# Second round of a software pipeline in an order of its own, and two weight pieces moved behind the token pieces in the small expert tile

**Trace summary.** The page is one execution under the profiler, slowest core; times in us unless marked ns, Lnnn a source line. Parts: engine busy times, 40 slices in busy tenths (PEclk is TensorE's granted clock), DMA queues, the critical chain, the costliest instruction groups (busy, mean ns, idle before and its releaser), DMA issues.

```text
span 1016.5 us, 17999 instructions
## 1 busy us (share of the span) xinstructions
PE 908.5 (89%) x5742; PEld 772.2 (76%) x5742; DVE 793.0 (78%) x2036; ACT 607.8 (60%) x1166; POOL 563.9 (55%) x463
## 2 busy tenths in 40 slices
PE   4789889788955789999999999999999999999995
PEld 3456556565644579989999989989989998998995
DVE  2799999999998576777877867777777777777773
ACT  2798888888884145555555545555555555555552
POOL 1104465677765616565755764665565576467533
PEclk9899899999995789999999999999999999999998
DMA  9643453555131305554645664465464565547532
GB/s 308 218 132 120 124 163 106 172 192 159 46 133 67 128 23 167 160 153 131 147 128 150 206 147 120 131 185 175 126 146 131 144 200 146 120 132 220 142 37 32
DMA packets 73267, 143.92 MB, mean 142 GB/s; under 512 B 9070, under 2 KB 62431, under 8 KB 69243
## 3 DMA queue, kind: packets, MB, share of 16 engines
q0 software_dynamic: 31136, 99.92, 36.7%
q1 hardware_dynamic: 42074, 43.30, 13.5%
HBM read 111.36 MB, written 31.83 MB: 141 GB/s over the span
## 4 chain that ended last, share of the span: by engine, by line
PE 58%; DVE 4%; issue 2%; ACT 1%; POOL 1%; DMA 0%; another core or an unknown queue 0%; DVEq 0%; ACTq 0%; POOLq 0%
PE hp L1520 29%; PE acc L1532 27%; PE xt L1507 2%; DVE wlo L1566 1%; ACT hid L1485 1%; DVE hhi L1796 1%; DVE ysum L1606 1%; DVE xlo L1570 1%; POOL out_rows L1445 0%; DMA out_rows<-yout,dest 0%; POOL out_rows L1453 0%; DVE hlo L1798 0%; ACT yout L1475 0%; ACT whi L1468 0%
## 5 line engine op out<-in xcount | busy, mean ns | idle before, releaser
L1485 ACT ACTIVATE hid<-hp,b 128x512 f32<-128x512 f32 (+1 forms) x248 | 158.9, 641 | 318.5 <-PE hp L1520 281.9
L1532 PE MATMUL acc<-whi,hhi 128*128 128x256 f32 x876 | 246.4, 281 | 0.8 <-issue 0.8
L1532 PE MATMUL acc<-whi,hlo 128*128 128x256 f32 x876 | 245.9, 281 | 0.4 <-issue 0.4
L1532 PE MATMUL acc<-wlo,hhi 128*128 128x256 f32 x876 | 245.8, 281 | 0.1
L1796 DVE CAST hhi<-hid 128x512 fp32r<-128x512 f32 (+1 forms) x240 | 101.1, 421 | 150.6 <-ACT hid L1485 140.4
L1520 PE MATMUL hp<-xhi,whi 128*128 128x512 f32 (+1 forms) x496 | 187.8, 379 | 18.7 <-ACT hid L1485 6.6
L1445 POOL DMA_INDIRECT out_rows<-yout,dest x108 | 179.6, 1663 | 44.6 <-issue 44.6
L165 POOL DMA_INDIRECT expert_lists<-tokens,slots x96 | 138.5, 1442 | 83.7 <-DVE slots L1078 55.1
L1520 PE MATMUL hp<-xhi,wlo 128*128 128x512 f32 (+1 forms) x496 | 184.0, 371 | 0.6 <-issue 0.5
L1520 PE MATMUL hp<-xlo,whi 128*128 128x512 f32 (+1 forms) x496 | 184.2, 371 | 0.0
L1532 PEld LDWEIGHTS acc<-wlo,hhi 128*128 128x128 f32 x876 | 165.9, 189 | 8.8 <-issue 0.5
(11 more groups left out here) (217 smaller groups left out, 1411.9 us busy)
## 6 DMA issues: line engine op xcount, KB each, us to landing
frames<-in_x SPq DMA_DIRECT2D x32, 512.0 KB
frames<-in_x SPq DMA_DIRECT2D x32, 256.0 KB
token_rows<-xs SPq DMA_DIRECT2D x16, 388.5 KB
out_rows<-h SPq DMA_DIRECT2D x16, 384.0 KB, 2.6
expert_lists<-setup SPq DMA_DIRECT2D x12, 280.0 KB
h<-token_rows,tile_tid POOLq DMA_INDIRECT x110
out_rows<-yout,dest POOLq DMA_INDIRECT x110
expert_lists<-tokens,slots POOLq DMA_INDIRECT x96
```

Of the source, the lines that this page charges most:

```text
L1485: act.activation(hid[:, c % 2, 0:j.r * P], hp[c % 2][:, 0:j.r * P], ACT.Relu, bias=b1[:, j.s, c:c + 1]).then_inc(hid_done, 1)
L1532: last = pe.matmul(acc_of(j, r), h_[:, c % 4, r * P:(r + 1) * P], w_[j.s][:, at:at + C], start=c == 0 and n == 0 and (r % 2 == 0 or j.last ...
```

**Timings so far.**

| | us |
|---|---|
| median of 3 runs | 1014.32 (1011.49 to 1016.56) |
| the profiled execution, its time | 1018.28 |
| its span | 1016.5 |
| TensorE matmul busy | 908.5 (89%) |
| VectorE busy | 793.0 (78%) |
| ScalarE busy | 607.8 (60%) |
| 200 to 250 us: VectorE, TensorE, ScalarE busy of 50.00 | 49.66, 44.16, 44.31 |
| 400 to 1016 us: TensorE, VectorE busy of 616.00 | 591.43, 456.51 |
| 400 to 1017 us: TensorE (line 1520) waits for `xlo`, 5 times in all | 5.5 |
| 400 to 1017 us: TensorE (line 1520) waits for `hid`, 7 times in all | 6.6 |

**Reference program.**

```python
y = swapaxes(x, 1, 2)                       # x: (32, 750, 256)
for _ in range(2):
    y = afb1d_low(y, h0)                    # 8-tap filter, stride 2
h = swapaxes(y, 1, 2)                       # (32, 192, 256)
xn = layernorm(h)
k, r = xn @ Wk.T, xn @ Wr.T; v = r
y = wkv_scan(-exp(time_decay), time_first, k, v)    # recurrence along the 192 steps
h = h + (sigmoid(r) * y) @ Wo.T
xn = layernorm(h)
logits = xn @ router_w + router_b
combine = softmax(top_2(logits)) as weights of 8 experts
for w1, b1, w2, b2, c in experts:           # 256 -> 1024 -> 256
    acc += (relu(xn @ w1 + b1) @ w2 + b2) * c
h = h + acc
```

**Patch.** Round 1 gets functions of its own on ScalarE, TensorE and VectorE. On TensorE the four projections of pair 0 stand ahead of the convolution of pair 1. On ScalarE the copies of the projections and the exponentials of pair 0's state stand ahead of the copy of pair 1's convolution. On VectorE the scan, the difference and the sum of weights of pair 0 stand ahead of the statistics of pair 1. GpSimd and the queue of loads keep their order. In the small tile, weight pieces 5 and 6 of the next tile go behind its second token piece: piece 5 at the end of chunk 6, pieces 6 and 7 in chunk 7.

```diff
-def rounds(body, drain):
+def rounds(body, drain, round_one=None):
...
     for i in range(PAIRS):
-        body(*pairs(i))
+        if i == 1 and round_one:
+            round_one(*pairs(i)[:2])
+        else:
+            body(*pairs(i))
...
+            def round_one(p0, p1):
+                kr(p1, 0)
+                kr(p1, 1)
+                kr(p1, 2)
+                kr(p1, 3)
+                sigmoid_exp(p1)
+                decays(p1)
+                now(p1)
+                hidden_in(p0)
+                log_sigmoid(p1)
+                root_1(p0)
+                norm_1(p0)
+                log_divisor(p1)
+                xnT_in(p0)
...
+            def round_one(p0, p1):
+                pe.wait_ge(loaded, 16 * 5)
+                for j in range(4):
+                    kr(p1, j)
+                conv(p0)
+                transpose_1(p0)
...
+            def round_one(p0, p1):
+                running_max(p1)
+                difference(p1)
+                sigmoid_divisor(p1)
+                weights_sum(p1)
+                for t in range(3):
+                    statistic_1(p0, t)
+                for t in range(3):
+                    mean_1(p0, t)
+                divisor(p1)
+                shift_1(p0)
+                value_now(p1)
+                log_sum(p1)
...
+SMALL_ORDER = [(0,), (1,), (2,), (3,), (4,), (), (), (6, 7)]
...
-                        w_low(n, c)
+                        if j.r == R:
+                            w_low(n, c)
+                        else:
+                            for k in SMALL_ORDER[c]:
+                                w_low(n, k)
...
                     if c in (5, 6) and n.exists():
                         x_low(n, c - 5)
+                        if j.r == RH and c == 6:
+                            w_low(n, 5)
```

More of the change, by code:

```diff
@@ L610, in drain @@
                     root_2(p2)
-            rounds(body, drain)
+            def round_one(p0, p1):
[12 more added lines that the diff above has]
+                xnT_in(p0)
+            rounds(body, drain, round_one)
         @block.tensor
```

**Estimate beforehand.** The prediction took VectorE to set the pace in the first stage and TensorE in the second. It summed 1014.3 + 6.4 (late round 2) - 1 (small tile) to about 1019.7 us, range 1014.5 to 1024.5.

**Effect.** New time over old: 1.0045, so close to no change.

Changed kernel 1022.1 us, kernel before 1017.95 us (medians of 37 runs each, taken in turn); the ratio is 1.0045, 95% interval 1.0026 to 1.0063. The change costs about 4.6 us (0.0045 x 1018). Single runs of one kernel spread by some 15 to 17 us, from 1008.79 to 1025.9 before and from 1013.37 to 1027.96 after. The profiled execution of the changed kernel happened to be a short one (1016.96 us), so the two profiles are compared by the places of single instructions and not by their spans.

The account below looks back on a forecast made before the run.

Parts of the forecast that it names:

- The sum for round 1: First stage: chain from pair 0's exponentials to pair 2's copy at 46.8 to 48.4 us, delaying later rounds 5.7 to 7.3.
- Projecting first frees the keys 3.7 us sooner: Round 1, TensorE: projecting pair 0 ahead of the convolution was to free its keys some 3.7 us sooner.
- The scan starts no sooner, since the seed waits for the zeroing stores: Round 1: scan needs the seed on GpSimd, released at 29.88 us by zeroing stores, so only clamps gain, about 0.7 us.
- From pair 1's copy to pair 2's convolution 5.9 us: Round 1: copy 0.8, statistics 1.4, pair 0's divisor 1.0, shift 0.2, normalisation 1.6, transposes 0.9, ending at 43.6 us.
- A late round 2 is not made good later: First stage: VectorE sets the pace, 49.66 of 50 us busy from 200 to 250 us, so no delay is recovered.
- The small tile: Second stage: token piece up to 1.4 us sooner, but the next hidden copy still holds TensorE; 1 us counted saved.
- 5.5 us of token waits: Second stage: five TensorE waits for token pieces at tile ends, 5.5 us in all; saving mostly becomes hidden-copy wait.

**Why the prediction was right.**

The forecast was 1019.7 us, 5.4 us over the 1014.3 known then, with chances of 0.54 for slower by over 0.5% and 0.38 for within 0.5%. Measured: 1022.1 against 1017.95 us, ratio 1.0045 (1.0026 to 1.0063). A loss was forecast and a loss of about its size came; the middle of the measurement lies a little under 0.5%, in the less likely of the two classes, and the interval reaches into both. The forecast started from a time of the kernel before that was 3.6 us under the one measured beside the change, which is why the changed kernel took 2.4 us more than forecast although the loss was smaller.

**The main cause, shown.** Round 2 opens later because pair 2's convolution stands in TensorE's order behind pair 1's transposes, and the new order makes these late: pair 1's hidden copy (ScalarE's copy of the pair's convolution) waits on ScalarE behind pair 0's exponentials (36.57 us instead of 25.83), then come statistics, normalisation and transposes. Pair 2's convolution began at 42.78 us instead of 34.29, and pair 2's hidden copy at 46.96 instead of 41.08; counted from pair 0's hidden copy, to allow for a first convolution of changing length, that is a delay of 5.92 us. With pair 2's convolution moved ahead of the transposes, and nothing else, the delay was 1.98 us, 3.20 us of the difference by the move and 0.74 by a sooner scan in that execution, and the kernel took 1018.48 us against 1018.29 before (ratio 0.9991, 0.9957 to 1.0026). With the new order of round 1 alone the delay was 5.66 us and the kernel took 1021.38 us against 1018.29; with the small tile's order alone the delay was 0.00.

**The sum for round 1 held.** It led from pair 0's exponentials over pair 1's copy, statistics, normalisation and transposes to pair 2's convolution, and put the end of the transposes at 43.6 us and pair 2's copy at 46.8 to 48.4. The convolution that follows the transposes started at 42.78 and the copy came at 46.96. Two smaller steps were wrong, and a third was too short; on the path they came to about a microsecond, in part against each other:

- *Projecting first frees the keys 3.7 us sooner.* They came 0.9 us sooner (copied by 28.20 instead of 29.08 us). The first projections took 5.45 us instead of 2.85, because TensorE's granted clock stood at 0.50 for most of them, the lower of its two levels (1.2 GHz). Before, the convolution that stood ahead of them began at that level (0.50 from 21 to 23 us), and the clock was at 1.00 from 24 us on, before the projections came at 25.71. The Trainium skill, page "TensorE: Matmul & The Clock Gate", Part 1, says that TensorE's default is the lower clock, that activity lifts it, and that the point of change moves from run to run; the trace agrees, with 5.45 us against 2.85 for the same eight matmuls, and 4.30 us in the execution with round 1's order alone.
- *The scan starts no sooner, since the seed waits for the zeroing stores.* It did wait for them, but they landed at 28.8 us instead of 29.9, so the scan came 1.06 us sooner. This is on the path: pair 1's copy started at 36.57 us, where the sum had 37.7. In the run with round 1's order alone the keys released the seed, the scan came another 1.59 us sooner (counted from pair 0's hidden copy), and pair 2's convolution started 1.58 us sooner; that its copy was only 0.26 us sooner is due to the convolution, which took 5.44 us instead of 4.12.
- *From pair 1's copy to pair 2's convolution 5.9 us.* It took 6.21, since the transposes ran at the lower clock (0.50; 1.54 us instead of the 0.88 of the kernel before).

The clock over the stretch of the first projections and of pair 2's convolution in the changed kernel (window, its length, busy times of TensorE, its weight loads, VectorE, ScalarE, GpSimd, granted clock, DMA share, GB/s):

```profile
24.00:25.00 1.00, 1.00 (x3) 0.42 (x2) 0.00 (x0) 0.00 (x0) 0.00 (x0) 0.50 1.08 392
...
29.00:30.00 1.00, 1.00 (x4) 0.38 (x2) 0.89 (x1) 0.49 (x1) 0.02 (x1) 1.00 1.10 349
...
43.00:44.00 1.00, 1.00 (x6) 0.55 (x6) 0.00 (x0) 0.38 (x1) 0.00 (x0) 0.50 0.00 0
...
45.00:46.00 1.00, 1.00 (x12) 0.69 (x10) 0.00 (x0) 0.00 (x0) 0.00 (x0) 1.00 0.00 0
```

**A late round 2 is not made good later: right in part.** The forecast took VectorE to set the pace of the first stage and so put the recovery at nothing. Of 5.92 us, 4.77 were left at the last pair's copy in the profiled execution of the change. In the three experiments that also opened round 2 late less was left: 3.16 of 5.66 us with round 1's order alone, 0.99 of 1.98 with the convolution moved ahead, 2.15 of 4.58 with pair 1's normalisation moved ahead. The kernel before had two rounds of 18.6 us between 92.9 and 130.1 us, at a mean clock of 0.91 and with VectorE busy for 34.71 of the 37.20 us; the change had one of 18.6 and one of 17.4, at 0.95. That is where most of the change's 1.15 us went; whether later starts bring fewer dips of the clock or these executions had fewer by chance is open.

**The small tile: the size came out, by luck, and where it comes from was not foreseen.** One microsecond was counted as left of 5.5 us of token waits, since ScalarE's first hidden copy of the next tile (the copy of its first matmuls' result) would hold TensorE anyway. That reasoning is what the trace shows inside the loop, where it left next to nothing: the two waits of one tile were 1.16 and 0.99 us before, 0.51 and 1.72 after, and the five small tiles from the second on took 92.55 and 92.41 us for the same stretch. The gain came from the first small tile alone, which stands outside the loop: 17.11 us without the new order, 15.86 to 15.90 with it, so 1.25 us. Its wait of 1.16 us was not among the 5.5 us that the forecast counted, as the profile puts it down to a weight piece. The kernel with the small tile's order alone took 1017.02 us against 1018.29, a ratio of 0.9983 (0.9957 to 1.0008).

That ScalarE is held by the turn of the loop is argued from the place only; no run took the loop away. At the end of that tile inside the loop, ScalarE's first hidden copy of the next tile began 3.1 us after the last matmul that it needed in the kernel before, and 3.8 us after it with the change; after the first small tile of the kernel before it was 0.2 us. Where the kernel before leaves the loop, after the loop's last small tile, it was 2.9 us too, so it is not only the turn back. The Trainium skill, page "Runtime: NRT & Kernel Launch", section "Instruction fetch mechanics", says that a taken branch out of the prefetched pages makes the engine wait for a fetch; the trace does not contradict it and does not prove it.

**How the parts add up.** 4.77 us at the last pair less 1.25 us are 3.5; 5.92 less 1.25 are 4.7. The measured 4.6 (2.6 to 6.4) holds both. The same sum, the delay at the last pair less 1.25 us where the small tile has its new order, gives 3.2 us for round 1's order alone (2.5 measured), -1.6 for the small tile's alone (-1.7), -0.3 with the convolution moved ahead (-0.9) and 0.9 with the normalisation moved ahead (1.5). All lie within 1.1 us of the measurement, though the intervals reach some 2 to 3.5 us to either side.

**What to carry to other kernels.**

When the first rounds of a pipeline get an order of their own, follow the chain of the *next* round too: each engine works in one fixed order, so what is put ahead of a short chain delays everything that stands behind that chain on the other engines. Here pair 0's state was made 1 us sooner and the next round opened 5.9 us later, of which 4.8 were left at the last round. And before a wait is worked on, look at the wait that follows it: at four small tiles inside the loop 2.6 us less of waiting for token pieces left the five tiles there about 0.1 us shorter in all, because the next wait was set by something that did not move; the 1.25 us came from the one tile outside the loop, where no such wait follows.

**What the runs showed of the hardware that was not expected.**

- The same 28 matmuls of pair 2's convolution, in the same order, took 4.12 us in one execution and 5.44 in another (the whole change and round 1 alone): TensorE had been idle for 7.9 and 7.5 us ahead of the transposes that precede it, and the granted clock was at 0.50 when it began. It was back at 1.00 some 2 us after the start in the one (by 45 us) and over 4 us after it in the other (by 49 us). In the run with pair 1's normalisation moved ahead on ScalarE, which let this convolution start 2.6 us sooner, half of that was lost to it (5.43 us).
- The very first convolution, with the same code ahead of it, let pair 0's hidden copy start at 15.3 us in three of the six profiled executions and at 17.6 to 18.4 us in the other three. Its 28 matmuls took 3.24 us in the kernel before and 6.17 with round 1's order alone, while the granted clock in the rows was 1.00 in both. What slowed it is not known. How much of these 2 to 3 us reaches the time of a run was not measured.
